# Two-layer cross-attention block: softmax sums of the first layer by TensorE, context-key blocks and early transfers placed anew

**Trace summary.** One profiled execution on the slowest core, in us unless ns is written; L12 is line 12 of the kernel. 1 busy time (PEld: TensorE's weight loads), 2 busy tenths in 40 slices (PEclk: granted clock), 3 DMA queues, 4 the chain that ended last, 5 costly groups with the idle time before them and its releaser, 6 DMA issues.

```text
span 70.8 us, 1603 instructions; the slowest of 8 cores (69.5 to 70.8 us)
## 1 busy us (share of the span) xinstructions
PE 63.7 (90%) x594; PEld 54.3 (77%) x594; DVE 34.2 (48%) x96; ACT 33.6 (48%) x124; POOL 15.6 (22%) x23
## 2 busy tenths in 40 slices
PE   5984949997989999999999997999999999979960
PEld 5974627996978989849778982999656989959950
DVE  0002799942920029797960037069997300470540
ACT  0600299950280335989639404027986529220700
POOL 7996002000300000368500002000386000110000
PEclk9999999999999999999999999999999999999999
DMA  0879999899999999999997100000000000000001
GB/s 2 252 81 280 343 272 263 175 292 263 292 280 252 240 357 336 326 244 305 243 329 243 35 0 0 0 0 0 0 0 0 9 0 0 0 0 9 0 0 46
DMA packets 7463, 10.22 MB, mean 144 GB/s; under 512 B 832, under 2 KB 5984, under 8 KB 7456
## 3 DMA queue, kind: packets, MB, share of 16 engines
q1 hardware_dynamic: 7264, 9.93, 49.8%
q10 hardware_dynamic: 192, 0.19, 0.9%
HBM read 10.03 MB, written 0.08 MB: 143 GB/s over the span
## 4 chain that ended last, share of the span: by engine, by line
PE 75%; DMA 7%; ACT 6%; DVE 4%; issue 2%; POOL 1%; SPq 1%
PE bank L418 14%; PE bank L318 8%; PE bank L364 8%; PE bank L278 8%; DMA first_k<-in_first_k 7%; PE bank L352 7%; PE bank L379 6%; ACT probs L662 6%; PE bank L395 5%; PE bank L310 4%; PE bank L302 3%; PE bank L290 3%; PE bank L295 2%; PE bank L643 2%; DVE nmax L775 2%
## 5 line engine op out<-in xcount | busy, mean ns | idle before, releaser
L662 ACT ACTIVATE probs<-bank,nmax 128x77 f32<-128x77 f32 (+1 forms) x40 | 13.3, 354 | 4.5 <-DVE nmax L775 4.4
L971 POOL TENSOR_TENSOR probs<-probs,recip 128x308 f32<-128x308 f32 (+1 forms) x9 | 7.5, 853 | 19.6 <-DVE recip L794 19.5
L418 PE MATMUL bank<-nT,w 128*128 128x128 f32 x80 | 10.2, 280 | 0.0
L418 PEld LDWEIGHTS bank<-nT,w 128*128 128x128 f32 x80 | 9.3, 191 | 0.6 <-issue 0.2
L318 PEld LDWEIGHTS bank<-ident,probs 128*77 128x77 f32 (+1 forms) x60 | 6.8, 147 | 3.0 <-POOL probs L971 1.8
L775 DVE TENSOR_REDUCE nmax<-bank 128x4 f32<-128x308 f32 (+2 forms) x16 | 7.9, 514 | 1.9 <-PE bank L302 1.6
L318 PE MATMUL bank<-ident,probs 128*77 128x128 f32 (+1 forms) x60 | 8.6, 277 | 0.1
L662 ACT ACTIVATION_READ_ACCUMULATOR probs<-bank,nmax 128x1 f32 x40 | 8.5, 213 | 0.0
L975 POOL TENSOR_TENSOR rstd<-mv,half 128x1 f32<-128x1 f32 x3 | 1.7, 553 | 21.8 <-DVE mv L855 21.8
L290 PE MATMUL bank<-const-float32-0.0 128*128 128x128 f32 x32 | 5.7, 351 | 0.8 <-PEq L1027 0.8
L364 PE MATMUL bank<-wo,oT 128*128 128x160 f32 x40 | 6.1, 304 | 0.0
(11 more groups left out here) (102 smaller groups left out, 101.5 us busy)
## 6 DMA issues: line engine op xcount, KB each, us to landing
w<-in_w SPq DMA_DIRECT2D x5, 640.0 KB, 8.1
wo<-in_wo SPq DMA_DIRECT2D x2, 800.0 KB, 13.2
wv<-in_wv SPq DMA_DIRECT2D x1, 1280.0 KB, 17.3
wk<-in_wk SPq DMA_DIRECT2D x1, 768.0 KB, 7.4
wk<-in_wk SPq DMA_DIRECT2D x2, 256.0 KB, 8.1
w<-in_w SPq DMA_DIRECT2D x1, 400.0 KB, 6.6
tails<-in_tails SPq DMA_DIRECT2D x6, 64.0 KB, 4.1
bias<-in_bias SPq DMA_DIRECT2D x1, 320.0 KB, 7.4
```

Source lines behind the costliest of these rows:

```text
L418: return nc.tensor.matmul(dst[:, n * TOK:n * TOK + TOK], w1[:, w, col:col + 128], nT[:, :], start=False, stop=last)
L662: done = nc.scalar.activation(probs[:, g, c], bank("S", a, tile)[:, j * keys:j * keys + keys], ACT.Exp, bias=nmax[:, a, g, first + j:first ...
L971: nc.gpsimd.tensor_tensor(p, p, recip[:, a, g, :].unsqueeze(2).broadcast_to([128, 4, keys]), ALU.mult).then_inc(norm_done, 1)
```

**Starting point.**

| what | value |
|---|---|
| time, median of 3 runs | 72.2 us (72.2 to 72.28) |
| the profiled execution: its own time, and its span | 72.61 us, 70.8 us |
| spans of the 8 cores | 69.5 to 70.8 us |
| TensorE matmul busy | 63.7 us (90%) |
| VectorE, ScalarE, GpSimd busy | 34.2, 33.6, 15.6 us |
| TensorE's granted clock | 9 of 9 in all 40 slices |
| share of the chain of waits: TensorE, DMA, ScalarE, VectorE | 75%, 7%, 6%, 4% |
| issue of the first context-key transfer | 2.58 us |
| end of the first layer's output projection (OUT) | about 17.4 us |

**Task.**

```python
def sdpa0(q, k, v):                    # 20 heads of width 8, 77 keys
    p = softmax(einsum('bhqd,bhkd->bhqk', q, k) / sqrt(8), axis=-1)
    return einsum('bhqk,bhkd->bhqd', p, v)
# (the object, other and ip parts have no context rows here)
x = sdpa0(x @ wq0, ctx @ wk0, ctx @ wv0) @ wo0 + bo0 + x          # 128 x 160 per core
n = layer_norm(x);  x = x + attention(n, n)                       # 20 heads of width 64
n = layer_norm(x);  x = x + attention(n, ctx)                     # 77 keys
x = x + (a * gelu(gate)) @ w2 + b2,   a, gate = split(layer_norm(x) @ w1 + b1)
```

**Change tried.**

- The first layer's softmax sums no longer come from ScalarE's accumulation or VectorE's reductions. `sums0` multiplies the turned exponentials by blocks of ones and so has each sum on the rows of its head (tile SUM); VectorE takes the reciprocal of the whole 128x256 tile. The spread, its two turns (RT) and the copy out of RT are gone. AV has two banks.
- Group 2 isn't subtracted by VectorE any more: ScalarE does four exponentials for it, none of which accumulates. Turned group 1 is copied out by VectorE instead of ScalarE.
- Context-key blocks 0 and 1 stand ahead of the fifth group's scores, block 2 ahead of the fifth turn; the residual product stands behind the head outputs.
- Nine tail transfers become five, four transfers of `wo0_tail` one; the first 768 KB of context keys come in two pieces (256 and 512 KB); the bias comes in two pieces, the larger behind three weight matrices, and GpSimd adds the first attention's bias.

```diff
-SUBTRACTED = ((0, 1), (0, 2), (0, 3), (2, 1), (2, 3))
+SUBTRACTED = ((0, 1), (0, 3), (2, 1), (2, 3))
+K2_LOADS = (range(0, 2), range(2, 6), range(6, 8), range(8, MB))
...
             load_keys(0)
+            load_keys(1)
             sp.dma_start(x_in[:, :], d["x"]).then_inc(ld_x, 16)
-            sp.dma_start(bias[:, :, :].rearrange("p k n -> p (k n)"), ...).then_inc(ld_bias, 16)
+            sp.dma_start(bias[:, 0, :], ...).then_inc(ld_bias0, 16)
+            sp.dma_start(wo0_tail[:, :], d["second"][0:TAIL, 3 * DIM:4 * DIM].unsqueeze(0).broadcast_to([4, TAIL, DIM])).then_inc(ld_wo0_tail, 16)
             sp.dma_start(vectors[:, :], d["vectors"]).then_inc(ld_vectors, 16)
-            for r in range(4):
-                sp.dma_start(wo0_tail[row_group(r), :], ...).then_inc(ld_wo0_tail, 16)
-            load_keys(1)
-            load_tail(WQ1, tails_1, 0, 0, 0, 512)
-            ... (eight more)
+            load_keys(2)
+            for first, w in ((0, WQ1), (2, WK1)):
+                sp.dma_start(tails_1[32 * first:32 * first + 64, 0:512], ...).then_inc(ld_tails_1, 16)
+            ... (three more)
             load_w1(WQ1)
             load_w1(WK1)
             load_w1(WV1)
+            sp.dma_start(bias[:, 1:4, :] ...).then_inc(ld_bias, 16)
...
+            def sums0():
+                for g in range(GROUPS - 1):
+                    pe.wait_ge(*is_drained("T", 0, g))
+                pe.wait_ge(ones_ready, 1)
+                free("SUM", 0)
+                for j in range(4):
+                    for g in range(GROUPS - 1):
+                        nc.tensor.matmul(bank("SUM", 0)[row_group(g), 0:TOK], head_ones[:, 4 * HD0 * j:4 * HD0 * (j + 1)],
+                                         probs_t[0][:, g, j * TOK:j * TOK + TOK], start=(j == 0), stop=(j == 3))
+                g, one = GROUPS - 1, nc.const_aps.tensor_like(1.0, v0[:, 0:4 * HD0])
+                pe.wait_ge(*is_drained("T", 0, g))
+                for j in range(4):
+                    done = nc.tensor.matmul(bank("SUM", 0)[row_group(j), TOK:2 * TOK], one, probs_t[0][:, g, j * TOK:j * TOK + TOK], start=True, stop=True)
+                done.then_inc(*fills("SUM", 0))
...
             products(bank("CV")[0:CTX, 0:DIM], ...).then_inc(*fills("CV"))
+            free("K2", 0)
+            pe.wait_ge(ld_wk2[0], 16)
+            context_keys(range(0, 2))
             pe.wait_ge(*is_drained("CQT"))
             pe.wait_ge(*is_drained("CKT"))
             scores0(GROUPS - 1)
             turn(0, 0)
             turn(0, 1)
             turn(0, 2)
             turn(0, 3)
-            free("K2", 0)
-            pe.wait_ge(ld_wk2[0], 16)
-            context_keys(range(0, 2))
+            pe.wait_ge(ld_wk2[1], 16)
+            context_keys(range(2, 3))
             turn(0, 4)
+            sums0()
+            heads0()
             pe.wait_ge(x0_ready, 1)
             residual(0)
-            context_keys(range(2, 3))
-            turn_reciprocals()
-            heads0()
-            pe.wait_ge(divided0, 1)
+            pe.wait_ge(*is_drained("AV", 0, 0))
             products(bank("OUT", 0)[:, 0:DIM], [(o0[:, 0, :], wo0)], False, False)
...
                         done = nc.scalar.activation(probs[:, g, c], bank("S", a, tile)[:, j * keys:j * keys + keys], ACT.Exp,
-                                                    bias=..., accum_out=total[:, a, g, first + j:first + j + 1])
+                                                    bias=..., accum_out=total[:, a, g, first + j:first + j + 1] if a else None)
...
-            turned(0, 1)
             turned(0, 2)
             turned(0, 4)
-            act.wait_ge(*is_filled("RT"))
-            nc.scalar.activation(spread_t[:, :], bank("RT")[:, 0:2 * TOK], ACT.Copy).then_inc(*drains("RT"))
...
             def divide_heads0():
+                dve.wait_ge(*is_filled("SUM", 0))
+                nc.vector.reciprocal(recip_t[:, :, :].rearrange("p h t -> p (h t)"), bank("SUM", 0)[:, 0:2 * TOK]).then_inc(*drains("SUM", 0))
                 dve.wait_ge(*is_filled("AV", 0, 0))
-                dve.wait_ge(*is_drained("RT"))
...
             maximum(0, 2)
-            subtract_maximum(0, 2)
             maximum(0, 3)
             subtract_maximum(0, 3)
             maximum(0, 4)
             turned(0, 0)
-            sums(0, 1)
-            sums(0, 2)
-            sums(0, 3)
-            reciprocals0()
+            turned(0, 1)
             turned(0, 3)
             divide_heads0()
...
             rstd_of(0)
+            pool.wait_ge(*is_drained("OUT", 0))
+            pool.wait_ge(ld_bias, 16)
+            nc.gpsimd.tensor_tensor(xb[:, 1, :], xb[:, 1, :], bias[:, 1, :], ALU.add).then_inc(x1_ready, 1)
```

More of the change, by code:

```diff
@@ L88, in psum_places @@
         ((0, 1, 2, 6, 7), [("S", 0, g) for g in range(GROUPS)]), ((3,), [("CV",)]),
-        ((4, 5, 3, 6, 0), [("T", 0, g) for g in range(GROUPS)]), ((1,), [("K2", 0)]),
-        ((4, 2, 7), [("OUT", 0), ("RT",), ("AV", 0, 0)]),
+        ((1, 5, 3, 6, 0), [("T", 0, g) for g in range(GROUPS)]), ((4,), [("K2", 0)]),
+        ((1, 2, 7, 5), [("OUT", 0), ("SUM", 0), ("AV", 0, 0), ("AV", 0, 1)]),
         ((3,), [("K2", 1)]), ((2, 6), [("LTT", 0), ("LT", 0)]),
@@ L148, in two_layers @@
         own_mask = sb("own_mask", [128, 4])
+        head_ones = sb("head_ones", [128, 20 * HD0])
         k0, k0_tail = sb("k0", [128, 4 * CTX]), sb("k0_tail", [128, 4 * CTX])
         v0 = sb("v0", [128, GROUPS * 20 * HD0])
-        o0, spread, spread_t = sb("o0", [128, 2, TOK]), sb("spread", [128, 256]), sb("spread_t", [128, 2 * TOK])
+        o0, recip_t = sb("o0", [128, 2, TOK]), sb("recip_t", [128, 2, TOK])
         xb = sb("xb", [128, 4, DIM])
@@ L172, in two_layers @@
         drained = [sem(f"drained{j}") for j in range(8)]
-        ld_k0, ld_k1, ld_q, ld_q_tail, ld_second, ld_ident, ld_wo0_tail, ld_x, ld_bias, ld_vectors = (
-            sem(f"ld_{n}") for n in ("k0", "k1", "q", "q_tail", "second", "ident", "wo0_tail", "x", "bias", "vectors"))
+        ld_k0, ld_k1, ld_q, ld_q_tail, ld_second, ld_ident, ld_wo0_tail, ld_x, ld_bias0, ld_bias, ld_vectors, ld_tails_1 = (
+            sem(f"ld_{n}") for n in ("k0", "k1", "q", "q_tail", "second", "ident", "wo0_tail", "x", "bias0", "bias", "vectors", "tails_1"))
         ld_wv2, ld_wo1, ld_wo2, ld_w2 = (sem(f"ld_{n}") for n in ("wv2", "wo1", "wo2", "w2"))
-        ld_wk2 = [sem(f"ld_wk2_{part}") for part in range(len(K2_PARTS))]
+        ld_wk2 = [sem(f"ld_wk2_{part}") for part in range(len(K2_LOADS))]
         ld_w1 = [sem(f"ld_w1_{j}") for j in range(5)]
-        ld_tail = [sem(f"ld_tail_{j}") for j in range(5)]
-        zeroed_q_tail, zeroed_v0, zeroed_ctx, zeroed_v2, zeroed_k2, eps_ready, x0_ready = (
-            sem(n) for n in ("zeroed_q_tail", "zeroed_v0", "zeroed_ctx", "zeroed_v2", "zeroed_k2", "eps_ready", "x0_ready"))
+        ld_tail = {j: sem(f"ld_tail_{j}") for j in (WQ2, WFF)}
+        zeroed_q_tail, zeroed_v0, zeroed_ctx, zeroed_v2, zeroed_k2, eps_ready, x0_ready, x1_ready, zeroed_ones, ones_ready = (
+            sem(n) for n in ("zeroed_q_tail", "zeroed_v0", "zeroed_ctx", "zeroed_v2", "zeroed_k2", "eps_ready", "x0_ready", "x1_ready", "zeroed_ones", "ones_ready"))
         own_mask_ready = sem("own_mask_ready")
         max_done, recip_done, norm_done = sem("max_done"), sem("recip_done"), sem("norm_done")
-        exp_done, summed, recip0, spread0, divided0 = (sem(n) for n in ("exp_done", "summed", "recip0", "spread0", "divided0"))
+        exp_done, summed = (sem(n) for n in ("exp_done", "summed"))
         divided = {a: sem(f"divided{a}") for a in (1, 2)}
@@ L217, in is_normed @@
             return (divided[a], 1) if (a, g) in BY_VECTOR else (norm_done, sum((a0, g0) not in BY_VECTOR for a0 in (1, 2) for g0 in range(GROUPS) if (a0, g0) <= (a, g)))
-        TAIL_LOADS = {WQ1: 3, WK1: 3, WQ2: 4, WFF: 4, WV1: 3}
+        TAIL_LOADS = {WQ2: 4, WFF: 5}
         @block.sync
@@ L230, in load_keys @@
             def load_keys(part):
-                cols = slice(128 * K2_PARTS[part][0], 128 * (K2_PARTS[part][-1] + 1))
+                cols = slice(128 * K2_LOADS[part][0], 128 * (K2_LOADS[part][-1] + 1))
                 sp.dma_start(wk2[:, :, cols], d["wk2"].rearrange("(c p) n -> p c n", p=128)[:, :, cols]).then_inc(ld_wk2[part], 16)
@@ L238, in _ @@
             load_keys(0)
+            load_keys(1)
             sp.dma_start(x_in[:, :], d["x"]).then_inc(ld_x, 16)
-            sp.dma_start(bias[:, :, :].rearrange("p k n -> p (k n)"), d["bias"].unsqueeze(0).broadcast_to([128, 4 * DIM])).then_inc(ld_bias, 16)
+            sp.dma_start(bias[:, 0, :], d["bias"][0:DIM].unsqueeze(0).broadcast_to([128, DIM])).then_inc(ld_bias0, 16)
+            sp.dma_start(wo0_tail[:, :], d["second"][0:TAIL, 3 * DIM:4 * DIM].unsqueeze(0).broadcast_to([4, TAIL, DIM])).then_inc(ld_wo0_tail, 16)
             sp.dma_start(vectors[:, :], d["vectors"]).then_inc(ld_vectors, 16)
-            for r in range(4):
```

(76 more changed lines are left out.)

**Outcome.** The kernel now needs 10.7% more time.

The changed kernel took 79.91 us (79.09 to 80.28), the kernel before 72.2 us: 1.107 times as long, interval 1.104 to 1.109. The profiled execution of the changed kernel took 80.28 us, with a span of 78.5 us on its slowest core and 74.5 to 78.5 us on the eight. Executions in which the cores of one die show a lower granted clock and take longer are left out of the intervals, and a kernel without an interval had too few others.

The account below looks back on a forecast made before the run. TensorE was taken to set the pace from 8 us to OUT's end, with holes: about 1.0 us added, about 1.0 us of hole filled, 0.45 us gained, so 72.2 less 0.45 gives 71.75 us, range 71.2 to 72.3.

Parts of the forecast that it names:

- a gain of 0.45 us: First layer to the end of OUT: overlap and the earlier query tail save 0.45 us, kept to the kernel's end.
- weights arrive with slack: Behind OUT: layer norm and remaining keys shift together, weights come in time, so the 0.45 us gain stays.
- overlap the head products: First layer, ahead of the output projection: the reciprocal runs during the head products; second wait (about 0.4 us) largely gone.
- exponentials without accumulation: ScalarE's first group: four without accumulator reads take about 1.0 us instead of 1.3; query tail some 0.3 us sooner.
- keys in the hole: Ahead of the fifth group's scores: two key blocks, at most 1.01 us, move into TensorE's idle 1.00 us.
- sums on TensorE: First layer: sum products add 1.26 us to TensorE, 1.04 us more once the two turns of 0.11 us go.
- strongest way to the other side: First layer: late keys and group 2's exponentials leave 1.04 us uncovered; OUT 0.5 us later, 72.7 us; chance of slower 0.15.
- The rival's other half: First layer: group 2's four exponentials, about 1.0 us in place of one, hold up its turn; chance of slower 0.15.

**Why the prediction was wrong.**

Forecast were 71.75 us and a gain of 0.45 us; measured were 79.91 us beside 72.2, a loss of 7.7.

**The main cause: three joined transfers were carried by 2 of the 16 DMA engines.** The prediction took it that weights arrive with slack, and so left the joined transfers out of the sum. That step failed, and it holds most of the loss. The change reads 128 KB of tails at a time through a pattern whose slowest dimension is 2 (`p (r n) -> r p n`). The joined tails alone, put into the kernel before, made it 79.06 us beside 73.07 on the same chip (1.081 times). The changed kernel with the same transfers in number, bytes, order and semaphore, but read from 64 plain rows, waited for no tails: they landed at 14.0 to 18.3 us on the eight cores instead of 22.7 to 25.1, and it took 74.67 us (73.07 to 76.04) beside 73.07 for the kernel before on that chip.

How many engines carry a transfer can be seen in the trace: it holds the writes to the transfer's semaphore with their times. On the slowest core after the change (us from the start):

```
five joined tail transfers, 41 writes: 9.9 10.6 13.6 | 14.3 ... 17.6 (30 writes) | 19.6 19.7 21.2 21.4 23.6 23.8 24.9 25.1
first weight matrix behind them, 16 writes: 19.2 to 20.4 (14 writes) | 25.3 26.4
second weight matrix, 16 writes: 21.3 to 22.6 (14 writes) | 26.9 28.0
```

A transfer over all engines shows 16 writes. Two of the five tails do; three show one write right behind their issue (9.9, 10.6 and 13.6 us) and two when data has landed: 3 x 3 + 2 x 16 = 41. And it is two engines that are late with everything behind them: the next weights have 14 writes within 1.3 us, and two that come 4.3 to 6.0 us behind those. That fits the other signs, the DMA share of 0.3 to 0.5 between 8 and 16 us and the single issues of over 2 us (two transfers on SyncE's queue took 2.95 us, one behind them 2.29). The long issues are at most a sign, and not the cause. With the tails joined in the kernel before, the first two took 1.23 us together and the landing came at 24.9 us all the same; with the tails read from 64 plain rows, the first two took 3.0 us together on the slowest core, and its tails landed by 18.2 us.

The Trainium skill, on its page "DMA: Bandwidth & Descriptors", section "Why a DMA increments its semaphore by 16 and not by 1", says that a transfer runs on the largest k up to 16 that divides the slowest dimension other than 1 of both patterns, and that the issuer itself writes the remaining 16 - k. By that rule the slowest dimensions here, 2 in the source and 64 in the destination, give k = 2, and the trace agrees: three times one early and two late writes. It agrees for the output weights' tail as well (four copies as the slowest dimension): 5 writes, one at 5.6 us and four from 12.4 to 13.8.

**The clock took more.** The prediction had no clock in it. While TensorE stood idle for 5.25 us ahead of the tail products, its granted clock fell from 2.4 to 1.2 GHz. On the slowest core the tail products took 2.25 us instead of 1.24, the main ones behind them 4.12 instead of 2.94. From the tail products to the third maximum of the second layer it was 10.7 to 12.2 us, depending on the core, instead of 9.25. With 14 products of zeros in the wait, the clock stayed at 2.4 GHz, that stage took 9.28 to 9.32 us and the kernel 76.6 us (1.056 times the kernel before on its chip). Of the 7.7 us between the slowest cores, 4.93 lie in the wait for the tails and 3.00 in the stage behind it; the first layer's 1.30 more are offset by scores that happened to begin 1.60 us earlier on that core.

**The reciprocal was not hidden.** The prediction said that VectorE's reciprocal of the 128x256 sums would overlap the head products, and had no row for its length. It took 1.76 us, from 14.32 to 16.08 us on the slowest core. The head products were done there by 15.35 us and the residual product by 15.82, and TensorE stood idle 0.70 us ahead of the output projection (0.41 us before). With a copy of 0.42 us in its place, which leaves the division out, the first layer took 9.97 us, with it 10.95, before 10.34. The direction of this step was thus wrong: a gain of 0.45 us was forecast for the layer, and a loss of 0.61 came on the cores that waited for nothing else. Without the reciprocal it would have been a gain of 0.37 us, so the other terms (exponentials without accumulation, keys in the hole, sums on TensorE) together were sized nearly right, though that kernel still spends 0.42 us on the copy and none was tried by itself.

The 128x20 reciprocal of the kernel before took 0.28 us, and that of 256 columns 1.76. An estimate from these two is (1.76 - 0.28) / 236 = 6.3 ns per column, where a copy of the same tile needs 0.42 us in all. The Trainium skill, on its page "VectorE: DVE Perf Modes", section "Walkthrough: the 8-slice pipeline in each mode", says that reciprocal runs on iterative divide operations with a repeat count of 8. The trace shows 4.2 times the time of the copy; the single steps don't show in it.

**The keys' transfer did come late on some cores.** The prediction's strongest way to the other side was the keys landing late in their new place, for a time of 72.7 us. That happened: with the change, the first key products began 2.44, 2.29 and 2.21 us behind the first scores on three cores (3, 1 and 7), and 1.82 to 1.88 us on the others. On those three the first layer took 11.64, 11.49 and 11.41 us, on the others 10.95 to 11.07. So of the 1.30 us that the first layer of the slowest core grew by, 0.6 are those of every core, with the reciprocal, and 0.7 go with the late keys. It is no matter of the narrow transfers: with all transfers wide, one core's key products began 2.92 us behind the scores, and its first layer took 12.12 us. The rival's other half didn't come, as the sixteen turns took 1.97 us before and after. What it lacked was the larger loss, from another transfer.

**What is left with all transfers wide.** The changed kernel with its four narrow transfers, the three tails and the output weights' tail, read from plain rows took 1.014 times the kernel before (1.007 to 1.021), about 1.0 us. The first layer has 0.8 of it (11.16 beside 10.36 us, medians of the cores), 0.6 with the reciprocal and 0.2 with late keys, and on some cores there was a further stall in the tail products, which is told below. So the change without its narrow transfers was slower too, and the forecast gain could have come at best with a cheaper reciprocal and keys that land in time; that a kernel so mended is faster wasn't shown.

**What to carry to other kernels.**

Before joining transfers, write down the slowest dimension of source and destination as the instruction gets them: a joined pattern with 2 in front puts all its bytes on two engines and holds up what comes behind. Count a transfer's semaphore writes in the trace; late stragglers of a constant number in all later transfers say that those engines are behind. Price an operation at the width that it will have, and for a wait on TensorE ask what the clock does behind it.

**What the runs showed of the hardware that wasn't expected.**

- **A late transfer is late for those behind it as well**: in the transfers of the first two weight matrices, issued behind 384 KB on two engines, those two were 4.3 to 6.0 us behind the other fourteen.
- **A stall inside TensorE's products**, in the kernels with wide transfers. It stands between two groups of tail products, where no wait for data is due. This is the chain of core 1 of the changed kernel with its four narrow transfers read from plain rows:

```profile
20.66 0.95 PE bank L406 x24
21.61 1.76 issue
23.38 1.00 PE bank L406 x9
...
25.97 4.87 PE bank L428 x24
```

  In the same kernel, each core's trace has one 16 KB packet of kind "instruction" on queue 8 that starts between 17 and 21 us, and the cores on which it starts at 19.6 us or later are those that stall:

| core | 2 | 3 | 4 | 0 | 5 | 7 | 6 | 1 |
|---|---|---|---|---|---|---|---|---|
| packet starts, us | 17.1 | 17.7 | 19.6 | 19.7 | 19.7 | 19.9 | 20.3 | 20.9 |
| packet takes, us | 0.94 | 1.04 | 0.94 | 0.94 | 1.37 | 0.90 | 0.94 | 0.90 |
| stall beyond the usual, us | 0 | 0 | 0.4 | 0.1 | 0.9 | 0.6 | 1.5 | 1.8 |

  On cores 1 and 6 the clock fell behind it, and from the tail products to the third maximum it was 14.4 and 14.1 us instead of 9.25. The kernel with the copy for the reciprocal has the stall at the same place on three cores (0.4, 0.4 and 0.9 us), and on a fourth one of 1.3 us at 33.0 us, behind the next such packet. In all nine stalls of 0.4 us or more TensorE goes on 1.2 to 1.6 us behind the end of a packet. TensorE waiting for its own instructions would explain this and part of the spread of these kernels (73.07 to 77.98 us). The change puts 38 more matmuls ahead of this place, and the kernel before has such packets from 17.9 to 20.1 us and no stall here. But whose instructions the packet holds isn't shown, and no run tried it; the kernel before, too, had an execution of 75.3 us on that chip.
- **The clock of a core is its own**: with the change, mean granted clocks were 0.935 to 0.977 on the eight cores, and the slowest core of the eight was also the one with the lowest.
